# A pre-norm decoder layer on eight cores: chunk loads on ScalarE's queue, key blocks and shifts from PSUM, high products first, new step lists

## The chip, the cores and the metric

The kernel runs on all 8 cores of one Trainium2 chip. Each core takes two of the 16 batch elements and works alone; the cores exchange nothing. The metric is device time in microseconds (us) of the slowest core. TensorE is called PE, its weight loads PEld, VectorE DVE, ScalarE ACT, GpSimd POOL, SyncE SP.

## What is computed

One decoder layer over x of shape (16, 256, 512), with three residual steps. Shortened from the reference:

```python
x = x + attn(layernorm(x))          # causal; 16 query heads of 32, ONE key/value head of 32
x = x + xattn(layernorm(x), ctx)    # 32 query heads of 16, 8 key/value groups of 16, context of 256,
                                    # a 256x256 mask and a padding mask per batch element
x = x + ffn(layernorm(x))           # to float16, 512 -> 2048, exact gelu, -> 512, float16
# attn and xattn: q, k, v projections with bias; softmax(q k^T * scale + mask) v; output projection with bias
```

All of it is fp32 but the float16 roundings of the last step.

## The kernel before

**Numbers.** Every fp32 operand of PE is split in two: a high part, rounded (a copy by ACT into an fp32r tile), and a low part, the difference (a subtraction by DVE or POOL). A product is then three: high x high, low x high, high x low.

**Chunks.** The weights and the transposed context come in 28 chunks of up to 128 x 1024 floats. Chunk 0 is the self k/v weights, 1 and 2 self wq, 3 cross k/v, 4 and 7 the context of the two batch elements, 5 and 6 self wo, 8 and 9 cross wq, 10 and 11 cross wo, 12 to 27 the feed-forward weights. `load_chunk` n issues the transfer into a staging tile; chunks 0 to 2 have a place each, the others share two places by turns, so that load n waits until the low part of chunk n-2 is made. `split_high` n on ACT (L592) waits for the transfer, `split_low` n (DVE L685 for 0 to 2, POOL L541 for the rest) waits for `split_high` n. `chunk_done(n)` is the semaphore of `split_low`.

**Stages.** S is self attention, C cross attention, followed by the batch element of the core (0 or 1) and often by the query tile (0 or 1): S0, S1, C0, C1, then the feed-forward part in 28 steps (`up`, `gelu`, `hidden`, `down`). For one attention and batch element: norm; `turn` (PE transposes, L911), `turned_high` (ACT L599) and `turned_low` (DVE L744); `k_project` (L931 and L934) into PSUM tile proj0; `k_high` (ACT L621) and `k_low` (DVE L755); `v_project`, `v_bias`, `v_turn`, `v_for_use` through proj1; `q_project` in two halves (L899), half 0 into proj0 and half 1 into proj1, with `q_high` (L609) and `q_low` (L750).

**Maxima before scores.** `max_unit` on PE (L976) multiplies queries with block-diagonal keys. These blocks are made by `k_spread`, one multiply with a 0/1 column per head block: DVE L764 for S (4 blocks), POOL L571 for C (8 blocks), read from the rounded keys in SBUF. `max_scan` on DVE (S: L790, C: L796) takes the row maxima, through two PSUM tiles by turns, into `row_max`. After the last scan of a query tile, `shifts` (DVE L803) negates the maxima and caps them, `shift_turn` (PE L987) turns them, `shift_copy` (ACT L635) copies them to SBUF, `spill_shift` (SP) writes them to DRAM and `stack_shift` (SP) reads them back as row 96 of the stacked queries. Queries go by DRAM too (`spill_q`, `stack_q`, SP), since their heads must move between partitions. `score_unit` (L1004, with a mask product L1007) then gives shifted scores in two PSUM tiles (four for the last tile of C1), `exponential` (ACT L646) the weights in two buffers of four units, `values_group` (L1029) sums. `invert`, `normalise`, `head_high`, `head_low` and `out_project` follow, and `add_residual`.

**Order.** Nothing is scheduled at run time. Five lists of steps (SYNC_ORDER, POOL_ORDER, SCALAR_ORDER, VECTOR_ORDER, TENSOR_ORDER) say in which order each engine runs its steps; each step waits on semaphores, and what stands behind it on that engine waits too. All DMAs are issued by SP from its own list. So a `load_chunk` that waits for POOL holds the stacks behind it, and the other way about. `freed` names, for each PSUM tile, the semaphore that gives it back: for proj0 after `k_project` it is the one that `k_low`'s last instruction raises.

**Start.** PE runs 28 transposes of the identity first (`keep_warm`, L905) and 14 more after `turn S0.1`, into a PSUM tile that is not yet in use. DVE's list starts with norm_stats S0, norm_apply S0, set_idents, turned_low S0.0, split_low 0-1, turned_low S0.1, split_low 2, k_low S0, v_for_use S0, k_spread S0.

## Time and profile before

| | us |
|---|---|
| runs (2): median, lowest, highest | 258.95, 258.09, 259.81 |
| the profiled execution | 259.17 |
| its span on the slowest core (core 3) | 257.4 |
| spans of the eight cores | 251.6, 250.6, 251.2, 257.4, 253.0, 252.4, 249.4, 250.4 |

The span runs from a core's first instruction to its last; the profiled execution's time has 1.8 us more. PE is busy for 238.2 us of the span, DVE for 162.6, ACT for 119.2, POOL for 117.8. The DMA queue of SP moves 29.8 MB. A matmul's end is modelled, so that a busy PE is not always PE at its peak. A granted clock of 1.00 is 2.4 GHz, one of 0.50 is 1.2 GHz; a window that holds both shows a value between.

### The profile page before, as it was taken

The page shows a single profiled execution, that of the slowest core. Times are in us where ns is not written, and L with a number is a line of the kernel's source. Part 1 is how long each engine was busy: PE and PEld are TensorE (multiplying, and loading weights), DVE is VectorE, ACT ScalarE, POOL GpSimd, SP SyncE. Part 2 cuts the span into 40 slices and gives each one's busy share as a digit, 9 for nine tenths or more (in the row PEclk, how much of TensorE's full clock was granted, in tenths as well). Part 3 has the DMA queues.
Part 4 walks back from the last instruction along what each step waited for, and adds up shares of the span by engine and source line. Part 5 has one row for each costly group of instructions (what it writes and reads, how often), then busy time and mean ns, then how long its engine had stood idle before and what let it go on. Part 6 is the DMA issues. An engine that isn't in the chain of part 4 may idle for free.

```text
span 257.4 us, 4004 instructions; the slowest of 8 cores (249.4 to 257.4 us)
## 1 busy us (share of the span) xinstructions
PE 238.2 (93%) x1346; PEld 163.7 (64%) x1346; DVE 162.6 (63%) x540; ACT 119.2 (46%) x198; POOL 117.8 (46%) x94
## 2 busy tenths in 40 slices
PE   6769999999799689899999999999999999999992
PEld 6659678354559333574944445353399989898881
DVE  5446784795465788979389998708565552150425
ACT  1422533562543322147566666779967262425210
POOL 6001935499727395007970011586373661064203
PEclk9956999999999859999999999999999999999998
DMA  6841189688659891553038359523413422040004
GB/s 142 268 145 45 54 203 247 158 253 191 119 155 138 208 177 24 83 88 62 3 89 162 43 173 114 157 65 112 163 59 107 163 73 94 3 130 32 3 0 163
DMA packets 26100, 30.03 MB, mean 117 GB/s; under 512 B 3544, under 2 KB 15448, under 8 KB 26072
## 3 DMA queue, kind: packets, MB, share of 16 engines
q1 hardware_dynamic: 26080, 29.78, 47.6%
q8 instruction: 11, 0.18, 0.3%
q14 instruction: 9, 0.07, 0.1%
HBM read 23.71 MB, written 5.87 MB: 115 GB/s over the span
## 4 chain that ended last, share of the span: by engine, by line
PE 70%; DVE 17%; issue 6%; DMA 4%; ACT 1%; SPq 0%; POOL 0%; DVEq 0%; ACTq 0%; POOLq 0%
PE proj L899 20%; PE up L1062 12%; PE down L1078 11%; PE score L1004 6%; DVE max L796 5%; PE max L976 5%; PE score L1007 4%; PE sums_ps L1029 4%; PE heads_ps L1029 4%; DMA probs<-in_self_wq 4%; DVE cross_row_max L796 3%; DVE self_row_max L790 1%; PE max L979 1%; PE proj L934 1%; DVE q L750 1%
## 5 line engine op out<-in xcount | busy, mean ns | idle before, releaser
L796 DVE CUSTOM_DVE_ANT_0 max<-max,mask_q 128x256 f32<-128x256 f32 x128 | 50.1, 453 | 5.0 <-issue 4.9
L646 ACT ACTIVATE probs<-score,padc_f 128x512 f32<-128x512 f32 x56 | 37.1, 688 | 20.4 <-PE score L1007 17.5
L869 DVE CAST hid<-h 128x256 fp32r<-128x256 f16 (+1 forms) x28 | 17.6, 642 | 29.9 <-PE down L1078 19.1
L976 PE MATMUL max<-cross_k_blocks,q 128*128 128x512 f32 x64 | 31.5, 520 | 3.1 <-DVE cross_row_max L796 2.9
L1062 PE MATMUL up<-xf,w0r 128*128 128x256 f32 (+1 forms) x224 | 32.9, 298 | 0.0
L1062 PEld LDWEIGHTS up<-xf,w0r 128*128 128x128 f32 x224 | 30.6, 190 | 3.2 <-ACT xf L662 0.8
L541 POOL TENSOR_TENSOR w0r<-stage,w0r 128x1024 fp32r<-128x1024 f32 x8 | 19.1, 2399 | 28.3 <-ACT w0r L592 28.3
L1078 PE MATMUL down<-w1r,hid 128*128 128x512 f32 x128 | 31.9, 393 | 0.0
L673 ACT ACTIVATE h<-up,bias 128x256 f16<-128x256 f32 (+1 forms) x28 | 14.0, 503 | 33.2 <-PE up L1062 25.6
L899 PE MATMUL proj<-xt,wq 128*128 128x256 f32 x192 | 26.6, 301 | 0.0
L899 PEld LDWEIGHTS proj<-xt,wq 128*128 128x128 f32 x192 | 25.5, 207 | 1.8 <-DVE xt L744 1.7
L1078 PEld LDWEIGHTS down<-w1r,hid 128*128 128x128 f32 x128 | 23.2, 188 | 4.3
L1004 PE MATMUL score<-cross_q_stack,cross_k_stack 97*128 97x512 f32 x56 | 25.0, 472 | 0.4 <-ACT probs L646 0.3
L541 POOL TENSOR_TENSOR w1r<-stage,w1r 128x1024 fp32r<-128x1024 f32 x8 | 19.1, 2397 | 13.6 <-ACT w1r L592 13.6
L899 PE MATMUL proj<-wo,ht 128*128 128x512 f32 x96 | 24.0, 399 | 0.4 <-DVE ht L852 0.4
L1007 PE MATMUL score<-cross_mask_k,ident 128*128 128x512 bf16 x56 | 21.9, 391 | 0.0
L976 PEld LDWEIGHTS max<-cross_k_blocks,q 128*128 128x128 f32 x64 | 12.7, 202 | 13.4 <-DVE cross_row_max L796 9.7
L790 DVE TENSOR_REDUCE self_row_max<-max 128x2 f32<-128x512 f32 (+1 forms) x24 | 16.0, 728 | 7.8 <-PE max L979 7.6
L899 PEld LDWEIGHTS proj<-wo,ht 128*128 128x128 f32 x96 | 17.8, 188 | 4.8 <-issue 1.4
L646 ACT ACTIVATE probs<-score 128x512 f32<-128x512 f32 x24 | 13.2, 594 | 14.6 <-PE score L1007 8.6
L796 DVE DVE_READ_ACCUMULATOR2_ANT cross_row_max<- 128x1 f32 x128 | 17.9, 140 | 0.0
L534 POOL TENSOR_SCALAR var_eps<-mv 128x2 f32<-128x2 f32 (+1 forms) x7 | 1.8, 258 | 35.0 <-DVE mv L713 35.0
(142 smaller groups left out, 398.7 us busy)
## 6 DMA issues: line engine op xcount, KB each, us to landing
stage<-in_w SPq DMA_DIRECT2D x16, 512.0 KB, 3.6
self_q_stack<-self_q_rows SPq DMA_DIRECT2D x12, 256.0 KB, 7.2
cross_q_stack<-cross_q_rows SPq DMA_DIRECT2D x12, 256.0 KB, 6.3
self_q_rows<-q SPq DMA_DIRECT2D x8, 256.0 KB, 3.4
cross_q_rows<-q SPq DMA_DIRECT2D x8, 256.0 KB, 3.3
x_keep<-in_x SPq DMA_DIRECT2D x4, 256.0 KB, 5.2
probs<-in_self_wq SPq DMA_DIRECT2D x2, 512.0 KB, 9.5
stage<-in_ctx_t SPq DMA_DIRECT2D x2, 512.0 KB, 6.5
```

The source lines that it names most:

```text
L541: pool.tensor_tensor(low, staged(n), high.bitcast(F32), ALU.subtract).then_inc(split_lo_pool, 1)
L646: act.activation(probs[:, place, u % 4, :], score_bank(A, m, u)[1][:, :], ACT.Exp, bias=pad, scale=A.scale).then_inc(A.exp_done, 1)
L790: dve.tensor_reduce(A.row_max[:, qt, blk:blk + nb, c], scores[:, :].rearrange("p (b k) -> p b k", b=nb), AX.X, ALU.max).then_inc(A.max_don ...
L796: mx = dve.tensor_tensor_reduce(one, one, mask_q[m][:, qt, :], 1.0, -FLOOR, ALU.add, ALU.max, A.row_max[:, qt, blk + j, c:c + 1])
L869: dve.tensor_copy(hid[:, n % RING, cols], h16[:, n % 2, cols]).then_inc(hid_ready, 1)
L899: mm = pe.matmul(out, a[x], b[y], start=first and k == 0, stop=last and k == 2)
L976: mm = pe.matmul(out, q_parts[m][0][:, c, qt * P:(qt + 1) * P], A.k_blocks[m][:, blk:blk + nb, 0:width], start=True, stop=not A.causal)
L1004: mm = pe.matmul(out, A.k_stack[m][0:A.stack, 0 if A.causal else g, kt * P:(kt + 1) * P], A.q_stack[m][:, qt, g * DC:(g + 1) * DC, :], sta ...
L1007: mm = pe.matmul(out, ident16[:, :], spread(A.mask_k0[:, kt, qt * P:(qt + 1) * P], DC), start=False, stop=True)
L1029: mm = pe.matmul(out_ps[32 * j:32 * j + 32, :], w_of(g), probs[:, groups[0] % 2, j, :], start=first, stop=last, tile_position=(0, 32 * j))
L1062: mm = pe.matmul(up_ps[n % 2][:, t0 * P:t1 * P], w0r[f // 4 % 3][h][:, k, f % 4 * P:(f % 4 + 1) * P], xf[:, k, t0 * P:t1 * P], start=(k == ...
L1078: mm = pe.matmul(down_ps[t][:, :], hid[:, n % RING, t * P:(t + 1) * P], w1r[f // 4 % 3][h][:, f % 4, :], start=(f == 0 and h == 0), stop=( ...
```

## The change

- **Loads.** `load_chunk` 3 to 27 moves from SP's list to ACT's, with the same wait for chunk n-2; 0 to 2 stay on SP. SP loads the self biases ahead of chunks 1 and 2, and the masks and pad words right behind x.
- **Keys.** DVE's `k_spread` for S goes. `k_low` now writes the four blocks itself, from PSUM (add the bias, multiply by the block's column), ahead of its subtraction; these blocks are no longer rounded by ACT's copy first. `k_high S1` no longer waits for the blocks of S0. C's `k_spread` stays on POOL.
- **Shifts.** `shift_turn` takes the raw maxima; `shifts` negates and caps them from PSUM into `shift_t`. `shift_copy` and `spill_shift` go, and `stack_shift` copies from SBUF to SBUF.
- **Products.** `k_project` starts on the high weights before their low part is made. `q_project` does, per 128 columns, high x high and high x low for all k, then waits for the low weights and does those.
- **Warm-up.** 8 more transposes in `k_project S0`, 6 in `v_turn S0`, 6 and 3 ahead of the two halves of `q_project S0`.
- **Lists.** All five are written anew. In the start, DVE does split_low 0, turned_low S0.0-1, split_low 1-2, k_low S0. `set_masks` moves from the end of S to its start. On POOL, `query_mask 0` moves to the start, and `k_spread C0` behind `root C0`.

```diff
-load_x 0, load_chunk 0-2, load_biases S, load_x 1, load_chunk 3-4, stack_k S0, load_out_bias S, spill_q S0, load_chunk 5, spill_shift S0.0,
+load_x 0, load_chunk 0, load_biases S, load_chunk 1-2, load_x 1, load_pad 0, load_masks, load_out_bias S, stack_k S0, spill_q S0,
+stack_shift S0.0, stack_q S0.0-1, stack_shift S0.1, spill_q S1, stack_q S1.0, stack_shift S1.0, stack_k S1, load_biases C, load_out_bias C,
...
-split_high 0, turned_high S0.0-1, split_high 1-2, k_high S0, v_bias S0, q_high S0.0, split_high 3, q_high S0.1, split_high 4,
+split_high 0, turned_high S0.0-1, split_high 1-2, k_high S0, v_bias S0, q_high S0.0, load_chunk 3-4, q_high S0.1, turned_high S1.0-1,
+split_high 3-4, k_high S1, load_chunk 5, v_bias S1, split_high 5, load_chunk 6, q_high S1.0-1, exponential S0.0-3, split_high 6,
...
+exponential C1.0-7, split_high 12-13, exponential C1.8, load_chunk 14, exponential C1.9, head_high C0.1, exponential C1.10, load_chunk 15,
+exponential C1.11, split_high 14, exponential C1.12-13, split_high 15, exponential C1.14-15, load_chunk 16, exponential C1.16-17,
+load_chunk 17, exponential C1.18-23, split_high 16, exponential C1.24-27, split_high 17, exponential C1.28, load_chunk 18,
...
-norm_stats S0, norm_apply S0, set_idents, turned_low S0.0, split_low 0-1, turned_low S0.1, split_low 2, k_low S0, v_for_use S0,
-k_spread S0, norm_stats S1, norm_apply S1, q_low S0.0, max_scan S0.0-1, q_low S0.1, max_scan S0.2-3, turned_low S1.0, shifts S0.0,
-turned_low S1.1, max_scan S0.4-6, k_low S1, max_scan S0.7-8, v_for_use S1, k_spread S1, max_scan S0.9-11, max_scan S1.0, shifts S0.1,
+norm_stats S0, norm_apply S0, split_low 0, turned_low S0.0-1, split_low 1-2, k_low S0, v_for_use S0, set_idents, norm_stats S1,
+norm_apply S1, set_masks, q_low S0.0, max_scan S0.0, q_low S0.1, max_scan S0.1-2, turned_low S1.0-1, max_scan S0.3-6, k_low S1,
+shifts S0.0, max_scan S0.7-8, v_for_use S1, max_scan S0.9, q_low S1.0, max_scan S0.10-11, max_scan S1.0, shifts S0.1, max_scan S1.1,
...
-            def spill_shift(A, m, t):
+            def stack_shift(A, m, t):
                 sp.wait_ge(A.shift_t_done, NT * m + t + 1)
...
+                sp.dma_start(A.q_stack[m][SHIFT_ROW:SHIFT_ROW + 1, t, :, :].bitcast(F32), A.shift_t[:, t, :].bitcast(F32)).then_inc(A.shift_stacked[m][t], 16)
...
+            def load_chunk(n):
+                if n - 2 >= FIRST:
+                    act.wait_ge(*chunk_done(n - 2))
+                act.dma_start(staged(n), chunks[n][0]).then_inc(chunk_in[n % 2], 16)
...
             def k_low(A, m):
+                if A.causal and m == 0:
+                    dve.wait_ge(ident_set, 8)
+                    dve.wait_ge(self_biases_in, 48)
                 dve.wait_ge(A.k_hi, m + 1)
+                if A.causal:
+                    for g in range(A.NB):
+                        dve.tensor_scalar(A.k_blocks[m][:, g, :], proj[0][:, 0:S], A.bk[:, 0:1], A.block_mask[:, g:g + 1], ALU.add, ALU.mult).then_inc(A.kb_ready, 1)
...
             def shifts(A, m, t):
-                dve.wait_ge(A.max_done, A.NU * m + A.max_units_of_tile[t])
+                dve.wait_ge(A.shift_t_ready, NT * m + t + 1)
                 if m:
-                    dve.wait_ge(A.shift_t_ready, NT * (m - 1) + t + 1)
-                dve.tensor_scalar(A.shift[:, t, :].rearrange("p (g c) -> p g c", c=DC), A.row_max[:, t, :, :], -1.0, SHIFT_MAX,
-                                  ALU.mult, ALU.min).then_inc(A.shift_ready, 1)
+                    dve.wait_ge(A.shift_stacked[m - 1][t], 16)
+                dve.tensor_scalar(A.shift_t[:, t, :], max_ps[0][0:A.NH, 0:P], -1.0, SHIFT_MAX, ALU.mult, ALU.min).then_inc(A.shift_t_done, 1)
...
             def k_project(A, m):
                 wait_free("proj0")
-                pe.wait_ge(*chunk_done(A.wkv_chunk))
+                pe.wait_ge(split_hi, A.wkv_chunk + 1)
                 pe.wait_ge(*((A.xt_hi, NT * (m + 1)) if A.causal else (split_hi, ctx_chunk[m] + 1)))
                 for part in range(2):
+                    if part:
+                        pe.wait_ge(*chunk_done(A.wkv_chunk))
...
+                if A.causal and m == 0:
+                    keep_warm(8)
...
             def q_project(A, m, half):
+                if A.causal and m == 0:
+                    keep_warm(6 // (half + 1))
                 wait_free(f"proj{half}")
-                pe.wait_ge(*chunk_done(A.wq_chunk))
+                pe.wait_ge(split_hi, A.wq_chunk + 1)
...
             def shift_turn(A, m, t):
                 wait_free("max0")
-                pe.wait_ge(A.shift_ready, NT * m + t + 1)
-                pe.transpose(max_ps[0][0:A.NH, 0:P], A.shift[:, t, :], ident[:, :]).then_inc(A.shift_t_ready, 1)
+                pe.wait_ge(A.max_done, A.NU * m + A.max_units_of_tile[t])
+                pe.transpose(max_ps[0][0:A.NH, 0:P], A.row_max[:, t, :, :].rearrange("p g c -> p (g c)"), ident[:, :]).then_inc(A.shift_t_ready, 1)
```

## Rows read from the trace of the kernel before

**Rows 1.** The page, core 3: engines' busy time; the chain that ended last, by engine.
```profile
PE 238.2 (93%) x1346; PEld 163.7 (64%) x1346; DVE 162.6 (63%) x540; ACT 119.2 (46%) x198; POOL 117.8 (46%) x94
...
PE 70%; DVE 17%; issue 6%; DMA 4%; ACT 1%; SPq 0%; POOL 0%; DVEq 0%; ACTq 0%; POOLq 0%
```
**Rows 2.** All cores: span and mean granted clock of PE.
```profile
core 0: 251.6 us, clock 0.999
...
core 3: 257.4 us, clock 0.964
...
core 6: 249.4 us, clock 1.000
```
**Rows 3.** Waits of core 0's PE, 0 to 104 us: us in total, times, longest.
```profile
PE max L976 <- DVE cross_row_max L796: 2.9, 11, 0.4
...
PE proj L934 <- DVE xt L744: 1.8, 2, 1.5
...
PE max L987 <- DVE self_shift L803: 1.0, 1, 1.0
```
**Rows 4.** Core 3 in order of time (start, us, engine, line) [idle before]: PE; ACT; DVE.
```profile
8.40 1.69 PE L905 MATMUL max<-ident 128*128 128x128 f32 x14
...
19.07 8.03 PE L899 MATMUL proj<-xt,wq 128*128 128x256 f32 x48
...
12.63 1.06 ACT L592 ACTIVATE wq<-probs 128x1024 fp32r<-128x1024 f32 x1 [0.28 <-DMA probs<-in_self_wq]
...
14.12 1.21 DVE L685 TENSOR_TENSOR wq<-probs,wq 128x1024 fp32r<-128x1024 f32 x1
```
**Rows 5.** Core 0 in order of time, PE.
```profile
14.39 0.71 PE L934 MATMUL proj<-xt,self_wkv 128*128 128x256 f32 x4 [1.50 <-DVE xt L744]
...
17.35 6.02 PE L899 MATMUL proj<-xt,wq 128*128 128x256 f32 x48
```
**Rows 6.** Core 3 by stretch: busy us of each engine, granted clock, DMA share, GB/s.
```profile
12.00:24.00 12.00, 9.96 (x50) 8.79 (x50) 6.99 (x16) 2.34 (x4) 0.95 (x2) 0.57 0.40 123
88.00:96.00 8.00, 7.17 (x15) 3.51 (x15) 6.95 (x44) 2.28 (x4) 7.78 (x6) 0.57 0.93 196
```
**Rows 7.** PE in order of time: core 3, core 3, then core 0.
```profile
86.30 0.73 PE L1004 MATMUL score<-self_q_stack,self_k_stack 97*128 97x512 f32 x2 [1.79 <-DMA self_q_stack<-self_q_rows]
...
102.93 0.28 PE L987 MATMUL max<-ident,cross_shift 128*32 128x128 f32 x1
...
96.67 0.28 PE L987 MATMUL max<-ident,cross_shift 128*32 128x128 f32 x1
```
**Rows 8.** Core 4 in order of time: DVE; POOL; PE, two.
```profile
32.38 4.29 DVE L764 TENSOR_SCALAR self_k_blocks<-self_k,self_block_mask 128x256 fp32r<-128x256 f32 x4
...
32.74 2.51 POOL L541 TENSOR_TENSOR wo<-stage,wo 128x1024 fp32r<-128x1024 f32 x1 [3.58 <-ACT wo L592]
...
37.33 0.49 PE L976 MATMUL max<-self_k_blocks,q 128*128 128x512 f32 x1 [2.13 <-DVE self_row_max L790]
...
37.70 4.62 PE L899 MATMUL proj<-xt,wq 128*128 128x256 f32 x24
```
**Rows 9.** Core 0, self shifts: the first pass; durations of all, ns min/median/max.
```profile
27.65 0.93 DVE L803 TENSOR_SCALAR self_shift<-self_row_max 128x16 f32<-128x16 f32 x1
...
L803 DVE TENSOR_SCALAR self_shift<-self_row_max x4: 164/548/1974, 27.7 to 61.7; 128x16 f32<-128x16 f32 x4
```
**Rows 10.** Groups of instructions, core 3: busy us, mean ns | idle before.
```profile
L750 DVE SCALAR_TENSOR_TENSOR q<-proj,self_bq,q 128x256 fp32r<-128x256 f32 x8 | 3.5, 474 | 1.0 <-ACT q L609 1.0
...
L764 DVE TENSOR_SCALAR self_k_blocks<-self_k,self_block_mask 128x256 fp32r<-128x256 f32 x8 | 2.3, 346 | 0.0
```
**Rows 11.** Chunk issues (ns min/median/max), landing (last number, us), core 1's stretch 168:180.
```profile
L405 SPq DMA_DIRECT2D stage<-in_w x16: 367/368/460, 148.5 to 229.5; - x16
...
stage<-in_w SPq DMA_DIRECT2D x16, 512.0 KB, 3.6
...
168.00:180.00 12.00, 12.00 (x76) 4.36 (x75) 8.33 (x13) 11.92 (x21) 5.71 (x4) 1.00 0.45 133
```

## The prediction before the run

> **What bounds the kernel now.** I began with the page: TensorE (PE) busy 93% of the span, and a chain of work that is 70% PE and 17% VectorE (DVE), with DMA at 4% [rows 1]. That would say: a PE stream, in which only its holes can be won. The reader is to see that PE is the chain nearly everywhere, and that the last 1.8 us of the measured 259.17 us lie outside the span (259.17 - 257.4).
>
> The view of all cores changes the question [rows 2]. Eight cores do equal work, yet they end between 249.4 and 257.4 us, and the time reported is that of the slowest. Core 3 has a mean granted clock of 0.964, cores 0 and 6 have 0.999 and 1.000. So two things count: what the undisturbed kernel takes (core 0, 251.6 us, is the slowest of those that lost neither clock nor the port told of below), and what one unlucky core loses on top.
>
> Core 3 loses twice. In 12:24 its granted clock is 0.57, which is mostly the 1.2 GHz level, and again in 88:96 [rows 6]. Before the first loss PE had worked on the 14 warm-up transposes (1.69 us), then idled around k_project as core 0 also did (1.50 us at the second wait [rows 5]); the 48 products of q_project then took 8.03 us [rows 4] against 6.02 us on core 0 [rows 5]. q_project ends at 27.10 on core 3 and 23.37 on core 0: 3.7 us. Before the second loss PE sat 1.79 us for a transfer of query rows [rows 7]. The shift turn of C0.0 runs at 102.93 on core 3 and at 96.67 on core 0 [rows 7], 6.26 us apart; 6.26 - 3.7 = 2.6 us for the second loss. 251.6 + 6.3 is 257.9, 0.5 above the 257.4 seen.
>
> Core 4 (and core 2 alike) loses otherwise: its four self key-block multiplies took 4.29 us while GpSimd (POOL) ran a 2.51 us subtraction [rows 8], where the eight on core 3 took 2.3 us together, 0.28 each [rows 10]. PE waited 2.13 us for DVE, and half a q_project then took 4.62 us instead of 3.0, half of core 0's 6.02: in all 2.1 + 1.6 = 3.7 us.
>
> On an undisturbed core, PE's named waits before 104 us are the scans of cross maxima (2.9), k_project's waits for the low tiles (1.8) and one shift (1.0) [rows 3]; none is for a DMA. Of the time behind that I expect no change except from ScalarE (ACT).
>
> **The change, part by part.**
>
> *Start.* k_project's high products no longer wait for the low half of the weights, and DVE turns both low tiles before it touches wq. Low products can so start some 1.5 us earlier than 14.39 [rows 5]. But q_project does not follow at once: it needs the second wq chunk rounded (ACT starts that at 12.63 and takes 1.06, so 13.7 [rows 4]), DVE's split of it (1.21 [rows 4]), and proj0, which k_low now gives back only after four block multiplies and its own subtraction: 5 x 0.44 = 2.2 us, 0.44 being the spacing of the PSUM-sourced L750 (3.5 us for eight [rows 10]). 13.7 + 1.2 + 2.2 = 17.1, against 17.35 before [rows 5]. If the three bias loads ahead of wq delay it nothing and the absent chunk loads behind it help, 16.1. Against that stand three transposes inside q_project, 3 x 0.12 = 0.4 us (14 took 1.69 [rows 4]). I book 0, bounds -1.2 and +1.5.
>
> *Warm-up.* 8 + 6 + 6 + 3 = 23 transposes, 23 x 0.12 = 2.8 us of PE work, all but the last 3 in waits. They leave no gap over about 0.8 us where 1.50 and more stood. I take core 3's first loss as gone (-3.7; bounds 0 and -3.7).
>
> *Key blocks and shifts from PSUM.* The key blocks cost 0.44 instead of 0.28 apiece, 4 x 0.16 = +0.6 for batch 1 (batch 0 is counted in the start), and they no longer meet POOL: core 4's 3.7 us are gone. A shift pass that took 0.93 us for 16 columns on core 0, where the shortest takes 0.16 [rows 9], stood ahead of turned_low S1.1 on the path: -0.77. The turn now takes the raw maxima, so PE's wait of 1.0 for the pass goes [rows 3]; the new pass sits behind the turn in place of ACT's copy, about as short: -1.0 in all. The SBUF page of the Trainium skill (SBUF — State Buffer, Who interferes with whom) says that a VectorE instruction in a two-port mode and a GpSimd instruction exclude each other for the whole instruction; VectorE: DVE Perf Modes, Mode 2×_2P, says that a PSUM source cannot use that mode. Rows 8 and 9 agree with both. By the second, the blocks would cost twice their streaming time, and the sum would be the same +0.6.
>
> *Shift rows.* The trip through DRAM goes: one issue and one landing less per shift, eight times. No PE wait is for a DMA on core 0 [rows 3], so 0 there; on core 3 the wait of 1.79 [rows 7] is for query rows behind other traffic, and these are now issued sooner. With it goes the second clock loss: -2.6, bounds 0 and -2.6.
>
> *Chunks from ACT.* 25 issues of 0.37 us [rows 11] are 9.2 us more on ACT, less the eight shift copies that leave. Queued behind each are exponentials or GELUs, for whose results PE waits; and 23 of the issues also wait for POOL's split of the chunk two before. ACT is busy 119 of 257 us [rows 1], so most of it falls in idle time. In 168:180, where core 1's ACT is busy 11.92 of 12 us [rows 11], three issues fall in or near: 3 x 0.37 = 1.1; half of it is hidden by the two spare score banks. I book +0.5, bounds 0 and 12 x 1.0 (below). SP, which lost those waits, now issues stacks at once.
>
> *Lists.* Work is the same. PE's 2.9 us for scans is DVE's speed, so an interleaving recovers little: -0.5, bounds -2.5 and +1.5.
>
> *Sum*, on the undisturbed core: 251.6 + 0 + 0.6 - 0.8 - 1.0 + 0.5 - 0.5 = 250.4, and with 1.8 outside it 252.2 us for the profiled execution. That one stands at 259.17, beside a median of 258.95; I leave 252.2 as the forecast, -2.6%.
>
> **The rivals.**
>
> *B, one core still loses clock.* The gap before a wait for proj0 and the scans of C0, where DVE sets the pace, remain, and one of eight cores is enough. For it: every time shown of before is near 258, so some core lost something each time. Against: the transposes. It gives 252.2 + 2.6 to 3.7, some 255.3.
>
> *C, ACT in order becomes the bound* (the other side). Place: a split_high that waits for its own chunk, issued only a few steps earlier, with exponentials or GELUs behind it. The chunk lands 3.6 us after its issue [rows 11]; between load_chunk 14 and split_high 14 lie only three exponentials, a head and one more load, some 2.8 us (an exponential and a head about 0.6 each, the issue 0.4). That is 0.8 us short; with 12 such late pairs held 1 us each beyond PE's slack, 252.2 + 12 = 264. It decides against the change once ACT holds PE over 6.7 us in all (258.95 - 252.2). Against: most chunks of the list have more steps between load and split, and ACT is idle over half of the span.
>
> *D, the second queue brings transfers forward.* Stack transfers stop sitting behind 512 KB chunks, and the self scores and scans move up and fill each other's holes: of PE's three waits of rows 3, 5.7 us in all, I have booked 1.0; most of the rest, some 3 us more, would give 249. DMA: Bandwidth & Descriptors (Queues, rings and completion order) says the 16 engines take turns between the rows of SP and ACT, packet by packet, which is this mechanism. Core 0 shows no PE wait for DMA, against it.
>
> *E, nothing of it shows*: the cores' losses move elsewhere and the time stays at 258.
>
> **How the numbers follow.** A 0.47 (252.2), B 0.23 (255.3), C 0.10 (264), D 0.13 (249), E 0.07 (258). A measurement of this kernel tells about 2% (5.2 us) from no change; faster means under 253.8. A lies under it in most of its own range (250 to 254.5), say 0.41 of 0.47, with D's 0.13 this is 0.54. Slower than 264.1 is the upper half of C and a little more: 0.07. The rest, 0.39, is within. The range runs from D to beyond E, 248.5 to 259, and leaves out C and the fringe of D.
>
> **What would show it.** Granted clock of 1.0 in 12:24 on every core; key blocks near 0.45 us each, four in under 2 us on all cores; no shift pass above 0.4 us; the shift turn C0.0 near 95.5; ACT issuing some 25 chunk loads with PE's waits on L646 still under 2 us in all; cores within 3 us of each other. Wrong would be: q_project S0 ending after 24.5 on an undisturbed core, or ACT waiting for stage landings while PE waits for ACT.

## The result and the profile after

Not faster: 260.63 us (median of 34 runs, 258.7 to 276.06) against 259.24 us (33 runs of the kernel before, beside them). The ratio is 1.0105, 95% interval 1.0074 to 1.0135: about 1% slower, and 1.6 us above the top of the predicted range. The medians are those of all runs, while this ratio and all below compare only the fast ones (a run is left out when one die's four cores took over 1% longer than the other's at a lower clock, or when it was over 1.5% above its kernel's fastest), so that a ratio is not the quotient of the medians beside it. The profiled execution took 262.28 us, 1.8 of them outside its span.

First the page of the slowest core (3), busy time and the chain that ended last:

```profile
PE 241.5 (93%) x1369; PEld 166.0 (64%) x1369; DVE 159.1 (61%) x540; ACT 118.9 (46%) x190; POOL 118.3 (45%) x94
...
PE 67%; DVE 12%; issue 6%; DMA 5%; ACT 4%; POOL 3%; SPq 1%; ACTq 0%; POOLq 0%; DVEq 0%
```

Against [rows 1] the chain has traded DVE (17 to 12%) for DMA, ACT and POOL (5 to 12% together). Then all cores:

```profile
core 0: 251.2 us, clock 0.996
core 1: 257.5 us, clock 0.979
core 2: 255.8 us, clock 0.978
core 3: 260.5 us, clock 0.973
core 4: 258.0 us, clock 0.983
core 5: 253.5 us, clock 0.986
core 6: 252.5 us, clock 0.993
core 7: 259.1 us, clock 0.979
```

Core 0 ends where core 0 ended before [rows 2]. Five others end 4.6 to 9.3 us later; before it was one, 5.8 later than core 0. Over all runs, cores with a granted clock of 0.999 or more: median span 251.1 in the changed kernel (34 of 280 cores), 250.5 in the 23 runs of before beside the first experiments (29 of 184). An undisturbed core got 0.6 us slower, not 1.2 faster, and the losses on top did not go.

Where core 0's time went shows in PE's waits, 0 to 104 us (us in total, times, longest), which answer to [rows 3]:

```profile
PE max L975 <- DVE cross_row_max L784: 2.8, 10, 0.4
...
PE score L1003 <- issue: 1.9, 1, 1.9
PE max L975 <- DVE self_shift_t L791: 0.5, 1, 0.5
...
PE proj L956 <- DVE self_k L751: 0.2, 1, 0.2
```

The waits at k_project and at shift_turn are gone, as predicted. A wait that the kernel before has not is there: 1.9 us ahead of the first score product, and 1.12 to 3.24 us on the eight cores. Such a stretch in which PE idles is called a hole below. Core 0 in order of time (start, us, engine, line), first the kernel before, then the changed one:

```profile
33.05 1.35 SPq L446 DMA_DIRECT2D self_q_stack<-self_q_rows  x3
35.60 0.40 SPq L405 DMA_DIRECT2D stage<-in_self_wo  x1
36.04 1.89 SPq L446 DMA_DIRECT2D self_q_stack<-self_q_rows  x3
...
40.21 0.39 PE L979 MATMUL max<-self_mask_q,ident 128*128 128x512 bf16 x1
40.66 0.47 PE L1004 MATMUL score<-self_q_stack,self_k_stack 97*128 97x512 f32 x1
```
```profile
29.37 0.38 ACTq L579 DMA_DIRECT2D stage<-in_self_wo  x1
...
31.96 0.58 SPq L465 DMA_DIRECT2D self_q_stack<-self_shift_t  x1
32.59 3.84 SPq L441 DMA_DIRECT2D self_q_stack<-self_q_rows  x6
33.74 0.37 ACTq L579 DMA_DIRECT2D stage<-in_self_wo  x1
...
39.50 0.39 PE L978 MATMUL max<-self_mask_q,ident 128*128 128x512 bf16 x1
41.77 0.47 PE L1003 MATMUL score<-self_q_stack,self_k_stack 97*128 97x512 f32 x1 [1.88 <-issue]
```

In the changed kernel SP issues the shift row and then six query transfers in a row, with a 512 KB chunk on ScalarE's queue among them. Before, three were issued at 33.05, and the chunk and the other three only at 35.60 and 36.04. The shift row stood ahead of the query stack in SP's list before too (as its write to DRAM), so this order alone is not new; new are the second stack right behind the first and the chunk 1.9 us sooner. The first stack is issued 0.46 us sooner than before, yet its last transfer took about 7.2 us to land instead of 6.1 and landed near 41.6 instead of 40.1. PE was done with the maxima at 39.89, 0.7 us sooner than before, and its first score began 1.1 us later: together the 1.88 us, as there had been next to nothing between the two. Before, that landing had been only some 0.5 us ahead of PE.

The second new hole is at the head of cross attention. Core 1 (POOL, POOL, PE), then core 7 (ACT, PE):

```profile
72.50 1.28 POOL L538 TENSOR_TENSOR x_keep<-x_keep,cross_bo 128x512 f32<-128x512 f32 x1 [3.57 <-DMA cross_bo<-in_cross_bo]
...
73.77 7.24 POOL L562 TENSOR_SCALAR cross_k_blocks<-cross_k,cross_block_mask 128x256 fp32r<-128x256 f32 x8
...
81.06 0.50 PE L975 MATMUL max<-cross_k_blocks,q 128*128 128x512 f32 x1 [2.19 <-POOL cross_k_blocks L562]
```
```profile
71.97 0.47 ACT L617 ACTIVATE cross_k<-proj,cross_bk 128x256 fp32r<-128x256 f32 x1 [3.22 <-DMA cross_bv<-in_cross_bv]
...
72.99 0.50 PE L1003 MATMUL score<-self_q_stack,self_k_stack 97*128 97x512 f32 x1 [2.45 <-ACT probs L636]
```

The third is at the start of the feed-forward part, 1.06 us on every core (core 0, ACT's table load and PE):

```profile
178.83 2.17 PE L1061 MATMUL up<-xf,w0r 128*128 128x256 f32 x16
...
180.14 1.28 ACT L663 ACT_TABLE_LOAD   x1 [0.87 <-PE up L1061]
...
182.06 2.14 PE L1061 MATMUL up<-xf,w0r 128*128 128x256 f32 x16 [1.06 <-ACT h L663]
```

Core 0 had started `up` at 180.90 before: here it was 2.07 us ahead; 1.06 of that went in this hole, and the core ended only 0.4 ahead. Where the other 0.6 us went is not placed.

Some cores with a long hole show a lower granted clock behind it. Windows of core 3, then core 1 (PE busy first, granted clock third from the end):

```profile
12.00:24.00 12.00, 10.36 (x75) 9.79 (x74) 9.06 (x22) 2.72 (x6) 2.39 (x4) 0.86 0.24 50
36.00:48.00 12.00, 8.76 (x59) 7.03 (x57) 3.88 (x8) 3.10 (x6) 9.43 (x6) 0.87 0.80 177
48.00:60.00 12.00, 11.87 (x52) 5.21 (x50) 7.90 (x15) 6.58 (x13) 2.38 (x1) 0.84 0.50 140
```
```profile
72.00:84.00 12.00, 9.40 (x66) 7.29 (x59) 5.77 (x21) 2.65 (x6) 11.50 (x11) 0.94 0.93 194
84.00:96.00 12.00, 10.96 (x35) 4.17 (x34) 8.67 (x52) 2.88 (x5) 3.71 (x3) 0.63 0.41 113
```

Core 3, idle 3.24 us at the first score, fell behind it; so did core 7 (2.63) and core 4 (1.92). Cores 0 and 1, idle 1.88 and 1.90, did not. Core 1 fell behind its 2.19 us wait for POOL; but core 5 fell in 72:96 as well (0.94, then 0.78), and it had no such wait. So a hole is not the whole of it; the counts over all profiles stand in the last section. 12:24 is better than before (0.86 against 0.57 on the one core that fell [rows 6]).

### The profile page after: what moved, and what is told of

It reads as the page before. It is cut to its first block, busy times and chain, and to the rows that moved or that the text cites. A ratio compares the mean times of both kernels' runs of the same rounds, so it can differ in the third digit from the quotient of the medians.

```text
span 260.5 us, 4032 instructions; the slowest of 8 cores (251.2 to 260.5 us)
## 1 busy us (share of the span) xinstructions
PE 241.5 (93%) x1369; PEld 166.0 (64%) x1369; DVE 159.1 (61%) x540; ACT 118.9 (46%) x190; POOL 118.3 (45%) x94
## 3 DMA queue, kind: packets, MB, share of 16 engines
q10 hardware_dynamic: 7568, 13.11, 17.1%
## 4 chain that ended last, share of the span: by engine, by line
PE 67%; DVE 12%; issue 6%; DMA 5%; ACT 4%; POOL 3%; SPq 1%; ACTq 0%; POOLq 0%; DVEq 0%
PE up L1061 11%; PE down L1077 11%; PE proj L886 9%; PE max L975 6%; PE score L1003 6%; PE proj L956 5%; PE score L1006 4%; PE sums_ps L1028 4%; DVE max L784 3%; PE heads_ps L1028 3%; DMA probs<-in_self_wq 3%; POOL cross_k_blocks L562 3%; PE proj L959 2%; ACT probs L636 2%; DVE cross_row_max L784 2%
## 5 line engine op out<-in xcount | busy, mean ns | idle before, releaser
L975 PE MATMUL max<-cross_k_blocks,q 128*128 128x512 f32 x64 | 32.3, 518 | 3.1 <-DVE cross_row_max L784 2.7
L856 DVE CAST hid<-h 128x256 fp32r<-128x256 f16 (+1 forms) x28 | 16.1, 590 | 29.2 <-ACT h L663 19.2
L532 POOL TENSOR_TENSOR w1r<-stage,w1r 128x1024 fp32r<-128x1024 f32 x8 | 19.7, 2469 | 19.8 <-ACT w1r L588 19.8
L636 ACT ACTIVATE probs<-score 128x512 f32<-128x512 f32 x24 | 13.8, 596 | 22.3 <-PE score L1006 15.9
L956 PE MATMUL proj<-xt,wq 128*128 128x256 f32 x128 | 19.8, 300 | 1.6 <-DVE self_k L751 1.6
L956 PEld LDWEIGHTS proj<-xt,wq 128*128 128x128 f32 x128 | 17.7, 204 | 2.8 <-DVE self_k L751 1.9
L532 POOL TENSOR_TENSOR wo<-stage,wo 128x1024 fp32r<-128x1024 f32 x4 | 9.5, 2382 | 18.4 <-ACT wo L588 18.3
```

The costliest lines, as they stand in the source:

```text
L532: pool.tensor_tensor(low, staged(n), high.bitcast(F32), ALU.subtract).then_inc(split_lo_pool, 1)
L636: act.activation(probs[:, place, u % 4, :], score_bank(A, m, u)[1][:, :], ACT.Exp, bias=pad, scale=A.scale).then_inc(A.exp_done, 1)
L856: dve.tensor_copy(hid[:, n % RING, cols], h16[:, n % 2, cols]).then_inc(hid_ready, 1)
L956: pe.matmul(place, wq[0][:, k, c * P:(c + 1) * P], xt[m][part][:, k, :], start=k == 0 and part == 0, stop=False)
L975: mm = pe.matmul(out, q_parts[m][0][:, c, qt * P:(qt + 1) * P], A.k_blocks[m][:, blk:blk + nb, 0:width], start=True, stop=not A.causal)
```

## The experiments

All ratios are to the kernel before; the changed kernel has 1.0105 (1.0074 to 1.0135).

**1. The stack ahead of the shift row.**

```diff
-stack_shift S0.0, stack_q S0.0-1, stack_shift S0.1,
+stack_q S0.0, stack_shift S0.0, stack_q S0.1, stack_shift S0.1,
```

> The changed kernel with one swap in SP's list: the query stack of S0.0 is issued ahead of the shift row of S0.0 instead of behind it. In the changed kernel PE stands idle ahead of the first score product on all eight cores, 1.12 to 3.24 us (1.88 on core 0), after its last maximum product at 39.5 us. Theory 1 (the list order holds the query stack back: it waits on SP for a shift that is turned at 29.8 and written at 31.9, though its rows had landed in DRAM near 30.5): the stack's three issues start near 30.5 instead of 32.6, the idle shrinks to under 0.5 us on core 0, and the kernel is 1 to 2 us faster than the changed one (about 258.5 to 260). Rival (the transfers are slow because chunk 6 and the second stack share the DMA engines with it): the idle keeps over 1 us. Rival (clock losses are independent of such holes): the idle goes, and the slowest core stays at 260.

256.77 us, ratio 0.9894 (0.9848 to 0.9939); measured again, with the last runs below:

> The changed kernel with the query stack of S0.0 ahead of its shift row, the same kernel as in the first comparison (0.9894, 6 runs), beside the two versions built up from the kernel before. Theory (that swap is worth what was seen): 0.985 to 0.995 again. Rival (part of the first ratio was the luck of six runs: with the same swap and two or three further edits the ratios were 0.9914, 0.9948, 0.9992): 0.995 to 1.000.

257.60 us, 0.9954 (0.9927 to 0.9982). Two names swapped turn the loss into a gain of 0.5 to 1.1%; the second set is longer, and by it part of the first ratio was luck, as the rival there had it. Core 0 of the first:

```profile
29.83 1.31 SPq L441 DMA_DIRECT2D self_q_stack<-self_q_rows  x3
32.03 0.59 SPq L465 DMA_DIRECT2D self_q_stack<-self_shift_t  x1
32.66 1.53 SPq L441 DMA_DIRECT2D self_q_stack<-self_q_rows  x3
...
39.61 0.58 PE L1003 MATMUL score<-self_q_stack,self_k_stack 97*128 97x512 f32 x1
```

The stack starts 2.8 us sooner and the hole is gone on all eight cores (in the second profile core 1 waits 1.0 for the shift row). Cores at full clock have a median of 249.4 (249.65 in the second set) against 251.1: 1.5 to 1.7 us, near the size of the hole. Those of the kernel before had 250.5 beside the first set and 251.0 beside the second.

**2. The chunk out of its way instead.** ScalarE's `load_chunk 6` moves behind `exponential S0.1`, its `split_high` behind `exponential S0.7`.

> The changed kernel, but ScalarE issues chunk 6 behind two exponentials of S0 instead of ahead of q_high S1.0, and splits it four exponentials later. Theory 1 (list order on SP): nothing changes at the first score product, PE is still idle 1.9 us ahead of it on core 0. Rival (contention: two 512 KB chunks issued at 29.4 and 33.7 us on ScalarE's queue share the DMA engines with the query stack issued at 32.6, whose landing takes 7.3 us): the stack lands about 1.5 us sooner, and the idle ahead of the first score shrinks to under 0.5 us on core 0; time 1 to 2 us under the changed kernel's. Risk: the later split of chunk 6 costs up to 1 us at S0's output projection.

257.44 us, 0.9954 (0.9917 to 0.9991). The stack leaves as late as in the changed kernel, lands in 4.4 us instead of 7.4 (core 0), and the hole is gone on seven cores (0.7 on core 6). My first theory had said that nothing would change here. So when the stack is issued and what is issued beside it both matter, and either remedy removes the hole. Core 0's six self query transfers in 30:42 (KB, median us from issue to landing) before, in the changed kernel and here, then its issues and the first score:

```profile
self_q_stack<-self_q_rows SPq DMA_DIRECT2D x6, 256.0 KB, 6.6
self_q_stack<-self_q_rows SPq DMA_DIRECT2D x6, 256.0 KB, 7.4
self_q_stack<-self_q_rows SPq DMA_DIRECT2D x6, 256.0 KB, 4.4
...
32.99 4.10 SPq L441 DMA_DIRECT2D self_q_stack<-self_q_rows  x6
...
39.95 0.58 PE L1003 MATMUL score<-self_q_stack,self_k_stack 97*128 97x512 f32 x1
```

**3. Chunk loads back on SP.** `load_chunk` 3 to 27 in SP's list at about the old places.

> The changed kernel with chunks 3 to 27 issued by SP again, at about the places in its list where the kernel before has them (chunk 5 ahead of the shift row of S0.0, 6 ahead of the query stack of S0.1, 12 to 15 around the last stacks, 16 to 27 at the end); the other parts of the change stay. Theory 1 (the second queue is not the cost; the order of stack and shift row is): PE's idle ahead of the first score stays at 1.5 us or more, time 260 to 262. Theory 2 (chunk loads from ScalarE's queue compete with the query stack, which sharing one queue prevented): the idle shrinks to under 0.7 us and the kernel gains 1 to 3 us. Third (the prediction's own: ScalarE pays 0.37 us for each issue and SP's waits for GpSimd hold back the stacks): waits for stacks grow, slower than 262.

258.85 us, 1.0100 (1.0043 to 1.0158), as the changed kernel. The first score does not wait on core 0, and 0.8 to 1.5 us on others, but up to 2.8 us of waits for the stacked self keys (`self_k_stack`) and for the other stack come instead. So moving the loads back gained nothing; as the waits moved with them, this run does not tell what the queue by itself is worth.

**4. The head of cross attention.**

```diff
-bias_residual C0.0, k_spread C0, bias_residual C0.1,
+k_spread C0, bias_residual C0.0-1,
...
-stack_shift S0.1, spill_q S1,
+stack_shift S0.1, load_biases C, load_out_bias C, spill_q S1,
```

> The changed kernel with GpSimd's k_spread C0 ahead of bias_residual C0.0 instead of behind it, and SP's cross bias loads moved from behind stack_k S1 to behind stack_shift S0.1. Theory (the new lists made GpSimd and the late bias loads the bound at the head of cross attention): in the changed kernel the eight block multiplies start at 70.68 us on core 0 and at 73.77 on core 1, where GpSimd had waited 3.57 us for the output bias, and PE waited 2.19 us for them there; on cores 4 and 7 ScalarE waited 3.2 us for the last cross bias and PE 2.2 to 2.5 us for its exponential. With this edit the multiplies start near 68.5 on undisturbed cores, all these waits are under 0.5 us, and no core has a granted clock under 0.9 in 84:96 that had it by them; kernel 1 to 3 us faster than the changed one. Rival (the clock falls there anyway, by the scan waits that the kernel before has too): the waits go, and the clock of 84:96 still falls on three or more cores, time as the changed kernel's.

258.56 us, 0.9948 (0.9911 to 0.9985). PE waits no more for POOL's blocks or for exponentials there, on any core; it still idles up to 3.4 us at the first score, untouched by this edit. The rival was partly right: three cores still show 0.90 to 0.93 in 72:96, where DVE's scans set PE's pace. Cores at full clock have 251.7, no better than the changed kernel's 251.1: the gain lies on the slowest cores.

**5. Combinations of these.** Edits 1, 2 and 4; edits 1 and 4:

> The changed kernel with the three edits of the runs before together: the query stack of S0.0 ahead of its shift row, chunk 6 issued and split later, k_spread C0 ahead of bias_residual C0.0 with the cross bias loads earlier. Theory (the two holes, first score and head of cross attention, are separate costs of the new lists): the gains add, -3.9 of the first edit and -2 of the third against the changed kernel's 260.6, about 254.5 to 255.5, ratio to the kernel before 0.982. The second edit overlaps the first in the same hole and adds nothing. Rival (the chunk edits and the stack swap overlap with the third, the scans of cross maxima bound the head of cross attention): 256.5 as the first edit alone.

> The changed kernel with two edits: the query stack of S0.0 ahead of its shift row, and k_spread C0 ahead of bias_residual C0.0 with the cross bias loads earlier (chunk 6 stays where the change put it). The first alone gave 0.9894 of the kernel before, the three edits together 0.9914. Theory (both holes are costs of the new lists, the late split of chunk 6 is a loss of its own): 0.983 to 0.988, 254.5 to 256. Rival (the third edit's gain lies on cores that others outlast, or its bias loads stand in front of the second query tile's stack): as with the three, 0.991.

257.72 us, 0.9914 (0.9876 to 0.9952), and 258.19 us, 0.9948 (0.9885 to 1.0012). They do not add, and the second is not shown faster than the kernel before, as its interval holds 1. All intervals of this group overlap, so that no order among them is shown.

**6. The head of the feed-forward part.** First `values_group C1.7` moved behind `up 1`; then, with edit 1, the old order (`out_project C1.0` between `up 1` and `up 2`, `head_low C1.0` ahead of `hidden 0`), and the same with edit 4:

> The changed kernel with the last values group of C1 moved behind up 0 and 1 on PE (and its inversion on VectorE behind hidden 1), to fill the 1.06 us that PE waited for the first GELU's table load and result at 182 us on every core. Theory (that wait is a cost of the new PE list, which moved the output projection C1.0 behind up 3): the wait falls under 0.2 us and each core ends about 1 us sooner, the kernel about 0.4% under the changed one. Rival (the hole moves to the output projection or to down): a wait of about the same size appears within 182 to 195 us and the time stays.

> The changed kernel with the query stack of S0.0 ahead of its shift row (0.9894 of the kernel before alone) and the head of the feed-forward part in the order of the kernel before: on PE out_project C1.0 between up 1 and up 2, on VectorE head_low C1.0 ahead of hidden 0. In the changed kernel PE waits 1.06 us there for the first GELU on every core, and core 0 reaches up 0 at 178.83 us against 180.90 before, yet ends only 0.4 us earlier. Theory (that hole is a cost of the new list and not of ScalarE's loads): the wait is under 0.2 us, a core at full clock ends 0.7 to 1 us sooner than with the stack edit alone (249.4), ratio 0.985 to 0.988. Rival (PE then waits for head_low or the projection instead, as when the values group was moved, which cost 2.0 + 1.1 us of new waits): a new wait of 0.5 us or more in 178 to 190 and ratio 0.989 or above.

> As the run before, with k_spread C0 ahead of bias_residual C0.0 and the cross bias loads earlier too. Theory (three holes of the lists, each with its own price): no PE wait over 1 us behind the start on a core with a normal start, slowest core within 5 us of the fastest, ratio 0.980 to 0.987. Rival (the third edit costs an undisturbed core what it saves the others: median of cores at full clock was 251.7 with it alone against 251.1 without): same ratio as the run before, within the intervals.

1.0138 (1.0085 to 1.0190), 1.0045 (1.0010 to 1.0081), 0.9992 (0.9949 to 1.0036): all three misses. The hole of 1.06 us goes and larger ones come: 2.0 and 1.1 in the first; in the second (core 0)

```profile
188.58 0.63 ACT L647 ACTIVATE ht<-heads 128x512 fp32r<-128x512 f32 x1 [2.64 <-POOL w1r L532]
...
189.12 0.46 ACT L663 ACTIVATE h<-up,bias 128x256 f16<-128x256 f32 x1
...
189.72 1.19 PE L1061 MATMUL up<-xf,w0r 128*128 128x256 f32 x8 [1.81 <-ACT h L663]
```

This is rival C in small: ACT stands 2.64 us until POOL has split the chunk two before, because a load is next in its list, and the head and the GELU that PE needs stand behind it. In the changed kernel no PE wait of that length stands there, only the 1.06; that its PE order hides ACT's wait is argued, not shown. Cores at full clock: 252.0 in the second run, against 249.4 of edit 1 alone.

**7. The warm-up, alone and left out.** The 23 transposes added to the kernel before; taken out of the changed kernel:

> The kernel before with nothing but the added warm-up: 8 transposes between the high and low products of k_project S0, 6 in v_turn S0, 6 and 3 ahead of the halves of q_project S0. Theory of the prediction (they hold the clock through the start, where core 3 lost 3.7 us): no core under 0.9 in 12:24 in the profile, the slowest core 1 to 3 us faster, 256 to 258. Rival (the losses of the start are rare or fall elsewhere as often; mean granted clock over all cores was 0.9864 in 23 runs of before and 0.9870 in 35 runs of the changed kernel, which has these transposes): no change, 259, and on an undisturbed core +0.4 us.

> The changed kernel without the added warm-up transposes (23 out, the 28 and the 14 stay). Theory of the prediction (each was worth its place): the clock falls in 12:24 on one or more cores and the kernel is 1 to 3 us slower than the changed one's 260.6. Rival (the clock losses that set the time come behind later holes, at the first score and at the head of cross attention): within 1 us of 260.6.

256.34 us, 0.9889 (0.9837 to 0.9941); and 263.05 us, 1.0140 (1.0094 to 1.0186). In the first no core fell in 12:24 (clock 1.00 on eight), yet four fell to 0.57 to 0.72 in 84:96. Cores at full clock had 251.3 against 250.7 of before beside them, +0.6: an undisturbed core pays, the slowest gains (3.2 us over a full-clock core, against 5.9 beside it). Without the transposes six of eight cores of the changed kernel show 0.72 to 0.86 in 12:24. The gain of adding them is shown. That the changed kernel needs them shows only in its windows: in time the two intervals, 1.0094 to 1.0186 and 1.0074 to 1.0135, overlap, so that no loss is shown.

**8. The key blocks, alone and undone.** `k_low` of the change in the kernel before; `k_spread` from SBUF back in the changed kernel, and that together with edits 1 and 4:

> The kernel before with nothing but the self key blocks changed: four multiplies from PSUM inside k_low, ahead of its subtraction, k_spread of S gone. The prediction booked +0.6 us on an undisturbed core for them (0.44 against 0.28 us each) and -3.7 us on cores where a multiply met GpSimd. Theory A (as booked, but the blocks measured 0.535 us each in the changed kernel, so +0.8): undisturbed cores +0.8, no multiply over 0.6 us on any core, kernel 257 to 259. Theory B (the blocks stand ahead of the subtraction that gives proj0 back, and PE waits there ahead of q_project S0 up to 1.6 us): cores lose 1 to 2 us in 15:18, kernel 260. Theory C (taking the blocks back in the changed kernel cost 1.4% with a 3.1 us wait of PE for maxima; the collisions are what matters): kernel before gains 1% here, 256.5.

> The changed kernel with the self key blocks made as before: k_low is the subtraction alone, and four multiplies from the rounded keys in SBUF follow v_for_use, for S0 and S1; ScalarE's k_high S1 waits for them again. Theory (four PSUM-sourced multiplies, 1.89 us, stand between the keys and the subtraction that gives proj0 back, and PE waits up to 1.64 us there ahead of q_project S0): that wait is gone on all cores, q_project S0 starts 0.3 to 1.6 us sooner, no core loses the clock in 12:24, the four multiplies take 1.1 to 1.4 us, with 2 or more where GpSimd runs at the same time; 1 us faster than the changed kernel (259.5). Rival (the multiplies must be paid anyway before the first maximum, and from SBUF they collide with GpSimd): q_project starts sooner, the first maxima wait for the blocks instead, and the time stays at 260.6 or gets worse.

> The two edits of the run before (query stack ahead of the shift row; k_spread C0 and cross bias loads earlier) and the self key blocks from SBUF again. Theory (three separate holes): the sum of both, 254 to 255, ratio 0.980 to 0.985. Rival (PE's wait for proj0 goes into a wait of the first maxima): as with the two edits alone.

257.06 us, 0.9935 (0.9895 to 0.9975): a gain. Undone: 1.0248 (1.0184 to 1.0312) and 1.0127 (1.0090 to 1.0163): 1.4 to 1.8% lost, where I had expected a gain. From PSUM a block takes 0.53 to 0.547 us on every core:

```profile
L750 DVE TENSOR_SCALAR self_k_blocks<-proj,self_bk,self_block_mask x8: 534/536/539, 13.6 to 30.8; 128x256 fp32r<-128x256 f32 x8
```

That is core 0 of the changed kernel (ns min/median/max). From SBUF, in the new lists (core 0 of the second of these three runs; DVE, POOL, PE, then the windows):

```profile
33.40 7.87 DVE L754 TENSOR_SCALAR self_k_blocks<-self_k,self_block_mask 128x256 fp32r<-128x256 f32 x4
34.26 1.84 POOL L505 MEMSET cross_k_stack<- 1x2048 f32 x1
...
41.92 0.80 PE L977 MATMUL max<-self_k_blocks,q 128*128 128x512 f32 x1 [3.08 <-DVE self_row_max L780]
```
```profile
24.00:36.00 12.00, 11.19 (x79) 8.99 (x80) 10.11 (x17) 4.86 (x7) 11.94 (x8) 1.00 0.73 208
36.00:48.00 12.00, 8.49 (x38) 5.25 (x37) 9.04 (x11) 2.89 (x7) 7.33 (x5) 0.74 0.61 145
```

Four multiplies last 7.87 us beside POOL's memsets, scans queue behind them, PE idles 3.1 us on seven cores, and the clock of 36:48 is 0.72 to 0.86 on all seven. On core 2, which idled 1.4, it is 1.00. The wait for proj0 did go, as the theory had it, and was the smaller thing.

**9. The shifts alone** on the kernel before, each pass where PE's turn has been reached:

> The kernel before with nothing but the shifts changed: raw maxima turned, VectorE negates and caps them from PSUM, the shift row copied from SBUF to SBUF; ScalarE's copy and the write to DRAM go; each pass stands where PE's turn has been reached, and the lists are else those of before. Theory of the prediction: -1.0 for PE's wait of 1.0 at shift_turn S1.1, -0.8 for the pass that collided with GpSimd, and one transfer less in front of each first score (8.4 us from turn to score on core 0 before, about 3 less): an undisturbed core 1 to 2 us faster than 250.5, the kernel at 257 to 258. Rival (VectorE now stands still for PE's turn before the pass, so that scans behind it come late): PE waits for scans grow by as much, time 259.

261.37 us, 1.0054 (1.0009 to 1.0099): slower. On core 0, PE's wait of 1.0 at the self turn went, but 1.55 us stand at `out_project S0.1` instead, behind the same DVE steps. A new loss shows at the cross shifts (core 0, DVE, then PE):

```profile
139.69 0.28 DVE L808 TENSOR_SCALAR cross_shift_t<-max 32x128 fp32r<-32x128 f32 x1 [1.06 <-PE max L991]
...
142.24 0.50 PE L980 MATMUL max<-cross_k_blocks,q 128*128 128x512 f32 x1 [1.65 <-DVE cross_row_max L801]
```

DVE stands until PE has made the turn, the next scan stands behind it, and PE then waits for that scan, 1.6 to 1.7 us on all eight cores where it was at most 0.4 before. The granted clock of 144:156 is 0.86 to 0.87 on four of them, and no core of any run kept full clock. That is a cost of this pass in the old list, not of the pass as such: in the changed kernel no wait for a cross scan is over 0.5 us.

**10. The parts that held, on the old lists.** Key blocks and warm-up; then also the products high first and the new start of DVE's list:

> The kernel before with two parts of the change: the self key blocks from PSUM in k_low (0.9935 alone) and the added warm-up transposes (0.9889 alone). Theory (the parts of the prediction that concern the clock and the collisions were right, and the loss came in with the lists): the gains add, ratio 0.980 to 0.985, 254 us. Rival (both work on the same slowest core): 0.989 as the warm-up alone.

> As the run before, with the products of the change too (k_project and q_project high first, for both attentions) and the start of VectorE's list as the change has it: split_low 0, both low tiles turned, then the splits of wq, set_idents behind v_for_use; all else of the lists, the loads, the shifts as before. The prediction booked 0 for the start, bounds -1.2 and +1.5. Theory (low products of k start 1.5 to 2 us earlier, q_project follows by 1 us where the wq chunk is there): 0.975 to 0.983, a core at full clock 0.5 us under the run before. Rival (proj0 is given back only after the five PSUM passes, and PE waits there up to 1.6 us as in the changed kernel): as the run before.

257.26 us, 0.9917 (0.9880 to 0.9955), and 256.05 us, 0.9881 (0.9830 to 0.9931). The second beats both kernels, as edit 1 does. Cores at full clock: 251.95 and 250.75 (the latter from eight cores only), beside 251.0 of the kernel before, so the start is worth 1.2 us there.

## Why the prediction was wrong

**The step that failed, and gives the sign, is on the shift rows and the stacks.** "No PE wait is for a DMA on core 0, so 0 there", and "SP, which lost those waits, now issues stacks at once". That no wait is seen does not say how near one is: before, the last transfer of the first score landed some 0.5 us ahead of PE. The change brings PE there 0.7 us sooner and the landing 1.5 us later, with the second stack right behind the first and a chunk beside it. Instead of 0: 1.9 us on an undisturbed core and 3.2 on core 3, with a clock of 0.87 behind it. Either remedy takes the ratio below 1, the stack first 1.0105 to 0.9894 and 0.9954, the chunk later to 0.9954. I had the rows of the SP list and did not add up when that transfer would land.

**The larger term is the slowest core, booked as equal to core 0.** The 260.63 us are 251.1 of a full-clock core, 1.8 outside the span and 7.7 that the slowest core takes beyond; the kernel before has 250.5 + 1.8 + 6.9. The forecast was 250.4 + 1.8 and nothing. Of its miss of 8.4 us, 0.7 is the undisturbed core and 7.7 this term. "That one stands at 259.17, beside a median of 258.95" already held such a loss, and the forecast took it off whole. Experiment 1 still has 5.6 of it (249.4 + 1.8 + 5.6). The warm-up term was right in kind: 0.9889 alone. That both clock losses of core 3 were then gone was not: other cores had them, in part behind the new holes. Rival B, at 255.3, had this mechanism with one core; it was five. The cores lay 9.3 us apart, where the main forecast wanted 3.

**Lists, booked -0.5.** PE reached the feed-forward part 2.07 us earlier on core 0 (178.83 against 180.90), so more than 0.5 had been recovered by then; the GELU wait, booked nowhere, took 1.06 back. That `k_spread C0` stood behind a bias that comes late I named as moved and did not price: 2.19 us on core 1, 2.45 by the same biases on core 7.

**The base.** 251.6, core 0 of one execution, was taken as the undisturbed kernel; the median is 250.5 there, and 250.2 to 251.0 beside the other sets. With it the same terms give 249.3, and the changed kernel's 251.1 is 1.8 us over that, about the hole at the first score; with that hole gone, experiment 1 has 249.4 and 249.65. The agreement is in part luck, as other terms missed in opposite directions: the warm-up costs an undisturbed core 0.6 and the GELU wait 1.06, both booked 0, and the start, booked 0 too, gave 1.2.

**Key blocks.** Sign and mechanism held: +0.6 on an undisturbed core was +0.8 (251.4 against 250.6), and the collisions went. Four blocks took 1.89 us, 0.47 apiece, for the 0.44 booked. "Rows 8 and 9 agree with both" said too much: they show passes from SBUF that stretch, and that those from PSUM do not shows only here (0.53 to 0.547 us).

**Start.** q_project S0 began at 15.82 to 17.51 us for the 16.1 to 17.1 forecast, with waits for proj0 of up to 1.64 us. Booked 0; experiment 10 measures its lower bound, 1.2 us.

**Shifts.** The wait of 1.0 at the turn became one of 0.5 behind it, where -1.0 was booked, and in the old lists (experiment 9) 1.6 us at the cross scans. The -0.8 for the first pass could not come in full either: PE's wait for the low tile behind that pass was 0.33 us before. The shift turn of C0.0 stood at 98.05 us on core 0, for a forecast near 95.5 and 96.67 before.

**ACT's issues, booked +0.5.** Rival C did not come about: PE's waits on exponentials stayed small but on cores 4 and 7, where late biases held ACT (2.15 and 2.45). Experiment 6 shows how near it is.

**Open.** How the last 1% is shared between holes and chance losses at the cross maxima (84:96) isn't settled: cores fall there in nearly every profile here, some of them with no single wait over 0.5 us ahead. ScalarE's issues were not tried without POOL's wait, which would race.

## What to carry to other kernels

Before moving a load or swapping two entries of an issue list, add up for the first consumer when its last transfer lands, with what is issued beside it: here a transfer that landed some 0.5 us ahead of its consumer was the next bound, though no wait showed it. Take the base from the cores at full clock over many runs, and price apart what the slowest core takes beyond them. Price each new hole of PE twice: its length, and on an unlucky core the lower clock behind it. A sum of parts that each gain (0.9935, 0.9889) can still lose if the orders around them are rewritten at once, so measure them on the old order first.

## What the runs showed of the hardware

- A DVE multiply of 128x256 from SBUF took 345 ns by itself and up to 3.2 us beside POOL's memsets of 1.8 us; from PSUM, with one more operand, it took 530 to 547 ns on all eight cores of the changed kernel. The Trainium skill (SBUF — State Buffer, Who interferes with whom) says that a VectorE instruction in a two-port mode and a GpSimd instruction exclude each other for the whole instruction; the stretched multiplies of experiment 8 agree.
- Core 0's self query stacks landed 7.4 us after their issue (median of six) with a 512 KB chunk issued 3.2 us ahead and another 1.2 us behind the first, and 4.4 us with only the one ahead; in the kernel before, with the chunk and the second stack issued later, 6.6 us.
- Idle at the first score and granted clock of 36:48, changed kernel, cores 0 to 7: 1.88, 1.90, 1.12, 3.24, 1.92, 1.58, 1.66, 2.63 us and 1.00, 1.00, 1.00, 0.87, 0.86, 1.00, 1.00, 0.86.
- Over all kept profiles: of the eight cores that idled 3.2 to 4.7 us at the first score every one shows a lower granted clock in 36:48; of 22 that idled 0.8 to 2.8 us there in the changed kernel and in experiments 4, 6 and 7, six do; of the 56 cores of the seven profiles of experiments 1, 2, 5 and 6 without that hole (at most 1.1 us) none does.
- A lower granted clock in 12:24 shows on 7 of 128 cores in the profiles with the 23 transposes, and on 13 of 32 in those without them.
